# Three residual-bias adds moved from GpSimd to TensorE passes and DMA copies, two layer-norm chains joined

**Trace summary.** How to read it: one execution, slowest core, us unless ns; L and a number is a source line. 1 busy time by engine, 2 the same in 40 slices (tenths; PEclk the granted TensorE clock), 3 DMA queues, 4 the chain that set the end, 5 groups by cost and what they waited for, 6 DMA issues and landing times.

```text
span 2949.1 us, 65783 instructions
## 1 busy us (share of the span) xinstructions
PE 2598.0 (88%) x16476; PEld 1941.7 (66%) x16476; DVE 2125.0 (72%) x4384; ACT 2200.0 (75%) x8062; POOL 2274.4 (77%) x4582
## 2 busy tenths in 40 slices
PE   4578899999999999999999989999999899999888
PEld 3446666666666666666666666666666666666666
DVE  3776777777777777777777777778777777777652
ACT  2477877777787877778787778877777878777752
POOL 1697887877788887778788778888777888777841
PEclk9679999999999999999999999999999999999999
DMA  3243333333333333333333333333333323333311
GB/s 106 51 80 62 80 72 69 76 79 72 68 79 70 74 72 78 67 75 74 67 77 78 72 72 75 72 72 72 79 73 70 78 61 81 72 75 69 65 33 29
DMA packets 617875, 209.88 MB, mean 71 GB/s; under 512 B 548304, under 2 KB 617296, under 8 KB 617296
## 3 DMA queue, kind: packets, MB, share of 16 engines
q1 hardware_dynamic: 612272, 206.65, 32.0%
q10 hardware_dynamic: 5280, 0.41, 0.2%
HBM read 55.99 MB, written 16.78 MB: 25 GB/s over the span
## 4 chain that ended last, share of the span: by engine, by line
POOL 33%; PE 31%; ACT 14%; issue 10%; DVE 6%; DMA 6%; POOLq 0%; ACTq 0%; DVEq 0%; SPq 0%
POOL pn L984 28%; PE L L450 18%; ACT ex L614 8%; PE L L471 7%; DMA pt<-pn 5%; ACT L614 3%; DVE total L799 3%; PE L L442 2%; POOL xr L1003 2%; POOL rstd L998 2%; PE O L547 1%; PE S L531 1%; ACT hq_hi L629 1%; ACT h L649 1%; DVE bn L903 1%
## 5 line engine op out<-in xcount | busy, mean ns | idle before, releaser
L984 POOL TENSOR_SCALAR pn<-ex,inv_total,inv_delta 128x128 uint8<-128x128 f32 x4096 | 1882.7, 478 | 518.2 <-DVE inv_total L807 508.3
L614 ACT ACTIVATE ex<-S,shift 128x128 f32<-128x128 f32 x4096 | 1310.7, 397 | 369.7 <-POOL pn L984 345.2
L775 DVE TENSOR_REDUCE negmax<-S 128x8 f32<-128x1024 f32 x512 | 621.9, 1215 | 243.8 <-PE S L531 242.8
L614 ACT ACTIVATION_READ_ACCUMULATOR ex<-S,shift 128x1 f32 x2432 | 571.8, 235 | 18.6 <-issue 18.6
L471 PE MATMUL L<-w,y 128*128 128x256 f32 x2048 | 485.7, 392 | 3.4 <-DVE xb L877 1.7
L450 PE MATMUL L<-hf_hi,w_hi 128*128 128x512 f32 x1024 | 436.3, 426 | 4.8 <-ACT gelu L642 3.9
L471 PEld LDWEIGHTS L<-w,y 128*128 128x128 f32 x2048 | 398.7, 199 | 60.1 <-DVE xb L877 3.1
L450 PE MATMUL L<-hf_lo,w_hi 128*128 128x512 f32 x1024 | 406.2, 397 | 0.0
L450 PE MATMUL L<-hf_hi,w_lo 128*128 128x512 f32 x1024 | 405.3, 396 | 0.0
L799 DVE TENSOR_REDUCE total<-ex 128x4 f32<-128x512 f32 (+1 forms) x352 | 273.4, 777 | 81.0 <-ACT ex L614 80.9
L531 PE MATMUL S<-km,qb 32*128 32x256 bf16 x2048 | 205.0, 277 | 137.3 <-ACT ex L614 112.0
(11 more groups left out here) (106 smaller groups left out, 4207.4 us busy)
## 6 DMA issues: line engine op xcount, KB each, us to landing
xin<-in_x SPq DMA_DIRECT2D x32, 512.0 KB, 3.6
xr<-in_x SPq DMA_DIRECT2D x32, 512.0 KB, 3.5
xin<-in_ctx SPq DMA_DIRECT2D x32, 512.0 KB, 3.5
out<-xb SPq DMA_DIRECT2D x64, 256.0 KB, 2.2
pt<-pn SPq DMA_TRANSPOSE x512, 3.0
y<-in_ff_w SPq DMA_DIRECT2D x2, 1024.0 KB, 9.8
w<-in_ff_w SPq DMA_DIRECT2D x1, 1024.0 KB, 18.0
ex<-in_a_wq SPq DMA_DIRECT2D x1, 256.0 KB, 3.8
```

The source lines that it names most:

```text
L614: last = act.activation(ex[:, r, h * P:(h + 1) * P], S[:, 2 * r + q, (h % 4) * P:(h % 4 + 1) * P], ACT.Exp, bias=shift[:, r, h:h + 1], sca ...
L775: dve.tensor_reduce(negmax[:, r, :], heads(S[:, 2 * r:2 * r + 2, :].rearrange("p a n -> p (a n)")), AX.X, ALU.max, negate=True).then_inc(m ...
L984: last = pool.tensor_scalar(low[:, h, :, 0], ex[:, r, h * P:(h + 1) * P], inv_total[:, r, h:h + 1], inv_delta[:, 4 * att + 3:4 * att + 4], ...
```

**Old kernel.**

| what | value |
|---|---|
| time, median of 3 runs (lowest to highest) | 2942.2 us (2940.1 to 2952.6) |
| the profiled execution: its time, its span | 2950.9 us, 2949.1 us |
| TensorE matmul, busy | 2598.0 us, 88% |
| GpSimd, busy | 2274.4 us, 77% |
| ScalarE, busy | 2200.0 us, 75% |
| VectorE, busy | 2125.0 us, 72% |
| the chain that ended last, by engine | POOL 33%, PE 31%, ACT 14%, issue 10%, DVE 6%, DMA 6% |
| share of 16 DMA engines used by the main queue | 32.0% |
| mean granted TensorE clock | 0.969 of full speed |

**Computes.**

```python
def _fq(x, delta, zp, n_bits):
    xq = jnp.clip(_round_ste(x / delta) + zp, 0.0, 2.0 ** n_bits - 1.0)
    return (xq - zp) * delta
def _attn(x, ctx, wq, wk, wv, wo, bo, dq, dk, dv, dw):     # 16 heads of 16 features
    ...
    sim = einsum('bhid,bhjd->bhij', _fq(q, dq, 128.0, 8), _fq(k, dk, 128.0, 8)) * SCALE
    attn = softmax(sim, axis=-1)
    out = einsum('bhij,bhjd->bhid', _fq(attn, dw, 0.0, 8), _fq(v, dv, 128.0, 8))
    return out.transpose(0, 2, 1, 3).reshape(b, n, D) @ wo + bo
h1 = _ln(x, ln1_g, ln1_b)
x = _attn(h1, h1, a1_wq, a1_wk, a1_wv, a1_wo, a1_bo, ...) + x
h2 = _ln(x, ln2_g, ln2_b)
x = _attn(h2, context, a2_wq, a2_wk, a2_wv, a2_wo, a2_bo, ...) + x
h3 = _ln(x, ln3_g, ln3_b)
a, g = split(h3 @ ff_w1 + ff_b1, 2, axis=-1)
x = a * gelu(g, approximate=False) @ ff_w2 + ff_b2 + x
```

**Modification.** The bias rows leave GpSimd. Each `whole_job` starts with one more matmul in float32r into the same accumulator: `pick` has ones in rows 0 and 32 and zeros elsewhere, and `bias2` holds the rounded bias in row 0 and the rounding's remainder in row 32. What is left of the three additions is a copy of the residual: `xb2` and `xb3` are filled by DMA from `xa` and `x2` on the SP queue, and `xr` is used as it was loaded. The layer-norm chains of the first norm (next group) and the third norm are one chain of four GpSimd operations at step 4, and the statistics of the first norm move one VectorE step earlier, behind those of the third. In the start, the request of the feed-forward weights (and all loads behind it) waits for the small parameters to land, and TensorE's first transposes no longer wait for the split weights.

```diff
--- before.py
+++ after.py
@@ -178,6 +178,8 @@
         out_scale = sb("out_scale", [P, 2], F32)
         score_scale = sb("score_scale", [P, 2], F32)
         bias_row = sb("bias_row", [P, 3, D], F32)
+        bias2 = sb("bias2", [P, 3, D], F32R)
+        pick = sb("pick", [P, P], F32R)
         v1_bias = sb("v1_bias", [P, D], F32)
         qk_bias = sb("qk_bias", [P, 3, C], F32)
         ff_bias = sb("ff_bias", [P, 2 * FB], F32)
@@ -241,8 +243,7 @@
         norm_x = [sem(f"norm_x{s}") for s in (1, 2, 3)]
         qk_cast = [sem(f"qk_cast{s}") for s in (1, 2)]
         v_cast = [sem(f"v_cast{s}") for s in (1, 2)]
-        xb1_done = sem("xb1_done"); xb2_done = sem("xb2_done")
-        xb3_done = sem("xb3_done")
+        xb2_in = sem("xb2_in"); xb3_in = sem("xb3_in")
         w2_in = sem("w2_in")
 
 
@@ -347,6 +348,7 @@
 
             load_proj(0)
             sp.dma_start(xin[:, :, :], of_group(x_v, 0)).then_inc(x_in, 16)
+            sp.wait_ge(par_in, 16 * 18)
             for c in range(C):
                 sp.dma_start(stage[2 + c], a["ff_w1"][c * P:(c + 1) * P, :]).then_inc(w_in[2], 16)
             load_proj(1)
@@ -383,8 +385,28 @@
                         sp.dma_start(xin[:, :, :], of_group(x_v, i + 1)).then_inc(x_in, 16)
                     if t == 3 and it.has(-3):
                         store(it, i - 3, 0)
+                    if t == 5 and it.has(-1):
+
+                        for b in range(NL):
+                            wait(sp, emptied[b], used_before(it, b))
+                            sp.sem_inc(sp_waited, 1)
+                        if it.has(-2):
+                            wait_emptied(sp, it, "wo2", 2)
+                            sp.sem_inc(sp_waited, 1)
+                            wait_emptied(sp, it, "wo2", 3)
+                            sp.sem_inc(sp_waited, 1)
+                        sp.dma_start(xb2[:, :, :], xa[:, :, :]).then_inc(xb2_in, 16)
                     if t == 8 and it.has(-3):
                         store(it, i - 3, 1)
+                    if t == 11 and it.has(-2):
+
+                        wait_emptied(sp, it, "wo2", 2)
+                        sp.sem_inc(sp_waited, 1)
+                        wait_emptied(sp, it, "wo2", 3)
+                        sp.sem_inc(sp_waited, 1)
+                        sp.wait_ge(out_done, (i - 2) * 32 + 16)
+                        sp.sem_inc(sp_waited, 1)
+                        sp.dma_start(xb3[:, :, :], x2[:, :, :]).then_inc(xb3_in, 16)
                     if t == 10 and it.has(0):
 
                         wait(sp, job_done, it.job("ln1T", 1) + 1 if it.has(1) else it.job("ctxT", 1) + 1)
@@ -467,8 +489,9 @@
             def whole_job(it, kind, arg, h, w, blocks):
 
                 dst = L[it.bank(kind, arg)][:, 0:D]
+                pe.matmul(dst, pick[:, :], bias2[:, ("wo1", "wo2", "down").index(kind), :], start=True, stop=False)
                 for c in range(blocks):
-                    last = pe.matmul(dst, h(c), w(c), start=c == 0, stop=c == blocks - 1)
+                    last = pe.matmul(dst, h(c), w(c), start=False, stop=c == blocks - 1)
                 last.then_inc(job_done, 1)
 
             hq, hf = (hq_hi, hq_lo), (hf_hi, hf_lo)
@@ -551,12 +574,14 @@
 
             def body(it):
                 if it.like == -1:
-                    pe.wait_ge(w_split, 1)
+                    pe.wait_ge(raw_read, 1)
                 if it.like == 1:
                     pe.wait_ge(w_split, 2)
                 if it.like == 2:
                     pe.wait_ge(w2_in, 16)
                 for t in range(STEPS):
+                    if it.like == -1 and t == 9:
+                        pe.wait_ge(w_split, 1)
 
                     f, ft = it.ahead(t + 1)
                     if t % 2 == 0 and f.has_duo(ft):
@@ -579,7 +604,7 @@
                     if it.like == 0 and t < 3:
                         raw_products(it, t)
                     if it.like == 0 and t == 3:
-                        pe.wait_ge(raw_read, 1)
+                        pe.wait_ge(raw_read, 2)
                     if b.has_duo(bt):
                         pv(b, bt)
 
@@ -704,6 +729,11 @@
             dve.wait_ge(const_done, done[0])
             dve.tensor_copy(bias_wide, ln_b[:, 0, :].unsqueeze(2).to_broadcast([P, C, P])).then_inc(par_done, 1)
             chain(dve.reciprocal(inv_delta[:, :], delta[:, :]))
+            chain(dve.memset(pick[:, :].bitcast(F32), 0.0))
+            for p in (0, 32):
+                chain(dve.tensor_scalar(pick[p:p + 1, :], ln_g[p:p + 1, 0, 0:1].to_broadcast([1, P]), 0.0, 1.0, ALU.mult, ALU.add))
+            chain(dve.tensor_copy(bias2[:, :, :], bias_row[:, :, :]))
+            chain(dve.tensor_tensor(bias2[32:33, :, :], bias_row[32:33, :, :], bias2[32:33, :, :].bitcast(F32), ALU.subtract))
             for n, (stg, d) in enumerate(((0, 0), (0, 1), (0, 2), (1, 4))):
                 chain(dve.tensor_scalar(row_scale[:, n, :], ln_g[:, stg, :], inv_delta[:, d:d + 1], None, ALU.mult))
             for n, d in ((4, 5), (5, 6)):
@@ -739,6 +769,7 @@
                 chain(dve.tensor_scalar(v1_bias[:, :], L[1][:, 0:D], inv_delta[:, 2:3], None, ALU.mult))
                 for j in range(2):
                     chain(dve.tensor_scalar(qk_bias[:, j, :], L[0][:, j * C:(j + 1) * C], inv_delta[:, j:j + 1], None, ALU.mult))
+                dve.sem_inc(raw_read, 1)
                 for j in range(4):
                     last = split_proj(0, j)
                 last.then_inc(w_split, 1)
@@ -854,15 +885,15 @@
                 elif kind == "wo1":
                     dve.wait_ge(job_done, it.job(kind, arg) + 1)
 
-                    dve.wait_ge(xb1_done, g + 1)
+                    dve.wait_ge(xr_in, (g + 1) * 16)
                     if arg == 0 and it.has(-1):
-                        dve.wait_ge(xb2_done, i)
+                        dve.wait_ge(xb2_in, i * 16)
                     dve.tensor_tensor(xa[:, arg, :], L[bank][:, 0:D], xr[:, arg, :], ALU.add).then_inc(emptied[bank], 1)
                 elif kind == "wo2":
                     dve.wait_ge(job_done, it.job(kind, arg) + 1)
-                    dve.wait_ge(xb2_done, g + 1)
+                    dve.wait_ge(xb2_in, (g + 1) * 16)
                     if arg == 0 and it.has(-2):
-                        dve.wait_ge(xb3_done, i - 1)
+                        dve.wait_ge(xb3_in, (i - 1) * 16)
                     dve.tensor_tensor(x2[:, arg, :], L[bank][:, 0:D], xb2[:, arg, :], ALU.add).then_inc(emptied[bank], 1)
                 elif kind == "up":
                     dve.wait_ge(job_done, it.job(kind, arg) + 1)
@@ -873,7 +904,7 @@
                                              in1=gelu[:, arg % 4, :], op0=ALU.add, op1=ALU.mult).then_inc(emptied[bank], 1)
                 elif kind == "down":
                     dve.wait_ge(job_done, it.job(kind, arg) + 1)
-                    dve.wait_ge(xb3_done, g + 1)
+                    dve.wait_ge(xb3_in, (g + 1) * 16)
                     dve.tensor_tensor(xb3[:, arg, :], L[bank][:, 0:D], xb3[:, arg, :], ALU.add).then_inc(emptied[bank], 1)
 
             def v_casts(it, st, arg, other):
@@ -924,7 +955,7 @@
                 if t == 3 and it.has(-2):
                     wait_x2(dve, it)
                     ln_stats(it, 2, x2, i - 2)
-                if t == 4 and it.has(1) and it.has(0):
+                if t == 3 and it.has(1) and it.has(0):
                     dve.wait_ge(x_in, (i + 2) * 16)
                     ln_stats(it, 0, xin, i + 1)
                 if it.like == 0:
@@ -986,22 +1017,27 @@
                                               ALU.mult, ALU.mult)
                 last.then_inc(norm_done, 1)
 
-            def ln_rstd(it, st, g):
-
-                pool.wait_ge(mv_done[st], g + 1)
-
-                wait(pool, norm_x[st], g)
-                pool.sem_inc(pool_waited, 1)
+            def ln_rstd(norms):
+
+                st = slice(norms[0][0], norms[-1][0] + 1, 2)
+                for k, g in norms:
+                    pool.wait_ge(mv_done[k], g + 1)
+                    wait(pool, norm_x[k], g)
+                    pool.sem_inc(pool_waited, 1)
+                k, g = norms[0]
                 pool.tensor_scalar(neg_mean[:, st, :], mv[:, st, :, 0], -1.0, None, ALU.mult)
-                pool.tensor_scalar(var_eps[:, st, :], mv[:, st, :, 1], EPS, None, ALU.add).then_inc(eps_done[st], 1)
-                pool.wait_ge(eps_done[st], 2 * g + 1)
-                pool.tensor_tensor(rstd[:, st, :], var_eps[:, st, :], minus_half[:, :], ALU.pow).then_inc(eps_done[st], 1)
-                pool.wait_ge(eps_done[st], 2 * g + 2)
-                pool.tensor_tensor(offset[:, st, :], neg_mean[:, st, :], rstd[:, st, :], ALU.mult).then_inc(rstd_done[st], 1)
-
-            def with_bias(dst, src, n):
-                return pool.tensor_tensor(dst[:, :, :], src[:, :, :], bias_row[:, n, :].unsqueeze(1).to_broadcast([P, GS, D]),
-                                          ALU.add)
```

(37 more changed lines are left out.)

**Effect.** The edit hardly moved the run time (+0.14%).

| | before | after |
|---|---|---|
| time, median of 20 runs (lowest to highest) | 2942.3 us (2937.6 to 2952.6) | 2946.2 us (2938.3 to 2953.2) |
| ratio after to before, 95% interval | | 1.0014 (1.0007 to 1.0020) |
| the profiled execution: time, span | 2950.9, 2949.1 us | 2938.3, 2936.5 us |
| GpSimd busy | 2274.4 us | 1990.3 us |

The change is worth nothing: 0.14% slower, 4 us. The profiled executions order the other way round, because the one of before lies near the slow end of its runs and the one of after is the fastest of its own.

What follows compares the result with a forecast made beforehand. TensorE and GpSimd were taken to bind the loop by turns: 2.6 us gained less 0.9 paid, 1.7 us times 32 iterations, 54 us, plus 11 at the start: 2942 - 54 - 11 = 2877 us, 2835 to 2925 in 8 of 10 cases.

Steps and rivals of the forecast that it cites:

- The start: Before the loop: feed-forward weights requested after the small parameters, earlier transposes included, were to give about 11 us back.
- the two sets of statistics: Layer-norm statistics standing together on VectorE were to stay beside the path, at no cost.
- GpSimd's relief: In the loop: three additions off GpSimd, with some of the joined chain, were to gain 2.6 us an iteration.
- the addition on the first residual: The only one of GpSimd's three additions taken to stand on the chain, 2.18 us an iteration.
- joined layer-norm chain: On GpSimd: one of three layer-norm chains saved, about 33 us of it the power operation; some counted as gain.
- The passes: Twelve more TensorE matmuls an iteration, 1.70 us; TensorE binds over a good half, so about 0.9 us is paid.
- The copies by DMA: The two residual copies in the loop were to stay beside the path, at no cost.
- the other side: TensorE bounds the loop: passes cost 54 us, relief gains 35, statistics cost 30; about 2980 us; slower given 0.10.

**Why the prediction was wrong.**

Forecast was 65 us faster, 2877 us; the time stayed where it was (ratio 1.0014, 1.0007 to 1.0020). The main cause: taking the three additions off GpSimd gained only 26 us (ratio 0.9913), and the twelve passes that replaced them on TensorE cost 25 us (ratio 1.0086). The start's 15 us (0.9949) went to the two sets of statistics, which now stand together on VectorE (with the layer norms put back as they were, the changed kernel's ratio fell from 1.0014 to 0.9963, about 15 us). The four terms add up to about 0 us; the changed kernel was 4 us slower, and intervals of 4 to 5 us on each term leave that difference open.

- *GpSimd's relief was to gain 2.6 us an iteration, 83 us.* This is the step that failed: with the three additions out and nothing else changed, the kernel gained 26 us. The forecast took the 2.18 us that the chain of waits gives to the addition on the first residual as the gain of removing it. With that addition alone removed, and no copy in its place, the kernel gained 10 us in all (ratio 0.9967), and in the traces none of it lies in the loop, where an iteration lasted 86.95 us with and without it. The chain names only the last releaser. The runner-up, the reciprocal of the same duo, ended 0.24 us before the addition did (1594.47 and 1594.71 us in the kernel before), and without the addition the next operation still starts 0.31 us after its reciprocal. With all three additions out, GpSimd waits 215 us more for reciprocals in exchange for 228 us less work.
- *Some of the joined layer-norm chain was counted as gain too.* About 33 us of the power operation were to go; it fell by 11.5 us (99.6 to 88.1), and the kernel with the chains apart again and all else as changed was no slower (ratio 1.0011, against 1.0014 with them joined).
- *Where the 26 us come from.* By the traces the addition at step 4 is the likely source, one that the chain does not name. The normalise operations behind it start 3.5 us after their reciprocal ended (averaged over 25 iterations), so that here GpSimd itself was late. With the additions out they start 2.5 us earlier (11.2 instead of 13.7 us after the iteration's first product with values). Of that TensorE's products get 0.7 us a step or two later, and an iteration of the loop lasted 86.23 us instead of 86.95. The addition at step 12 was followed by 2.50 us of waiting for a reciprocal (at 1572.47 us in the kernel before), so that little was to be won there. All this was read, not isolated by a run.
- *TensorE's clock may have a share in the 26 us.* The four runs with the additions out had a mean granted clock of 0.973, the eleven runs of the kernel before beside them 0.970. An estimate: at 0.970 some 177 us were spent at half speed (twice the missing share of the time), at 0.973 some 158 us, and 19 us less of half speed is worth 10 us at most. It is not all of the gain, since iterations at the full clock throughout lasted 85.7 us instead of 86.6. Whether the relief raised the clock is not shown.
- *The passes were to cost 0.9 us an iteration, as TensorE paces a good half of it.* Right in size: with the passes alone the kernel took 25 us more, 0.8 us an iteration. In the changed kernel a pass and the job's own first matmul start 0.12 us apart (1502.27 and 1502.39 us). The Trainium skill, page "TensorE: Matmul & The Clock Gate", section "Wait — 56ns, not 53.3ns?", gives N / 2.4 GHz plus about 2.5 ns between starts; an estimate from it for 256 columns at the full clock is 109 ns, and the trace agrees to 10%.
- *The two sets of statistics were to stay beside the path.* Wrong, and dear: the normalised rows' remainder, `hq_lo`, is made behind them in VectorE's order, and TensorE's query projections wait for it, 16.8 us in all against 1.6 us in the kernel with the norms put back. That is as much as the 15 us that putting them back gained; that the wait is the whole of the cost was read, not isolated.
- *The start was to gain 11 us.* It gained 15 us (0.9949, 0.9934 to 0.9963). The mechanism was right: the last small parameter landed 9.6 us earlier once the feed-forward weights were requested behind it.
- *The copies by DMA were to stay beside the path.* The kernel with the copies and no additions was 26 us faster, so whatever they cost was less than the relief brought; they were not measured by themselves. They did not hide the gain of the addition on the first residual, which has no copy.

The strongest case for the other side, with TensorE bounding the whole loop, had the relief nearer the truth (35 us, 26 measured), though by luck, since it too put it at the addition on the first residual. It saw that the statistics cost something (30 us, 15 measured). It charged the passes twice what they cost (54 us, 25 measured).

**What to carry to other kernels.**

Before a piece of the chain of waits is booked as a gain, look at what else its successor waits for: the gain ends at the runner-up, here a reciprocal that ended 0.24 us before a piece of 2.35 us did. A piece whose successor has had all else for long (here 3.5 us) is worth more, on the chain or not. An engine with long waits in its column (here 508 us for reciprocals) can turn relief into more waiting, while work that was added to TensorE here was paid in good part (25 us for 384 passes). And work that is moved one step earlier on an in-order engine stands in front of all that follows it: move it behind what the pacing engine needs next.

**What the runs showed of the hardware.**

TensorE's granted clock fell to half, from 2.4 to 1.2 GHz, mostly for 3.4 us at a time, in 12 of 25 iterations of the kernel before, and there always near the same place. In the kernel before one such stretch began at 1438.7 us, after TensorE had waited 2.28 us for transposed probabilities. The stretch itself and the 8.7 us before it, by windows (length; busy us of PE, PEld, DVE, ACT, POOL with counts; granted clock, DMA share, GB/s):

```profile
1438.70:1442.10 3.40, 3.40 (x11) 2.74 (x10) 3.24 (x10) 3.40 (x15) 3.25 (x9) 0.50 0.41 77
1430.00:1438.70 8.70, 6.42 (x61) 5.13 (x60) 7.84 (x21) 7.16 (x31) 8.70 (x18) 1.00 0.33 74
```

And TensorE's timeline there:

```profile
1437.27 0.41 PE L547 MATMUL O<-pt,vp 128*32 128x128 f16 x8 [2.28 <-DMA pt<-pn]
```

The wait alone does not tell when the clock falls: one iteration later the same product waited 2.29 us (it began at 1524.62 us), and the clock stayed at its full level.

By the distance of the same product in successive iterations, those with such a stretch took 87.3 to 87.5 us in the kernel before, the others 86.3 to 86.7. The mean granted clock of the profiled executions was 0.969 before and 0.974 after, which goes with the longer span of the first.
